# Stacks stored as rows of three parts, routing spread over the batches, and the expert blocks' bias and gelu on ScalarE

### What does this kernel compute?

```python
def _L1_ffn_ref(hidden_states, router_weight, router_bias, gate_up_proj, gate_up_proj_bias, down_proj, down_proj_bias):
    ...
    logits = x @ router_weight.T + router_bias
    topk_logits, topk_idx = jax.lax.top_k(logits, TOP_K)
    topk_w = jax.nn.softmax(topk_logits.astype(jnp.float32), axis=-1)
    combine = jnp.zeros((N, E), dtype=jnp.float32)
    combine = combine.at[jnp.arange(N)[:, None], topk_idx].set(topk_w)
    gate_up = jnp.einsum('nd,ejd->nej', x, gate_up_proj) + gate_up_proj_bias
    gate, up = jnp.split(gate_up, 2, axis=-1)
    gate = jnp.minimum(gate, SWIGLU_LIMIT)
    up = jnp.clip(up, -SWIGLU_LIMIT, SWIGLU_LIMIT)
    act = (up + 1.0) * gate * jax.nn.sigmoid(SWIGLU_ALPHA * gate)
    out = jnp.einsum('nei,edi->ned', act, down_proj) + down_proj_bias
    y = jnp.einsum('ned,ne->nd', out, combine.astype(out.dtype))
    return y.reshape(B, S, D)
...
    x = x + _L0_xattn_ref(_layernorm(x, axis=-1), ctx_1024, ctx_1024)
    x = x + _L0_ffn_ref(_layernorm(x, axis=-1), L0_ffn_kernel, L0_ffn_input_scale, L0_ffn_kernel_scale, L0_ffn_bias)
    x = x + _L1_xattn_ref(_layernorm(x, axis=-1), ctx_1024, L1_xattn_Wq, L1_xattn_Wkv, L1_xattn_Wproj, L1_xattn_bproj)
    x = x + _L1_ffn_ref(_layernorm(x, axis=-1), L1_ffn_router_weight, L1_ffn_router_bias, L1_ffn_gate_up_proj, L1_ffn_gate_up_proj_bias, L1_ffn_down_proj, L1_ffn_down_proj_bias)
```

### Which lines change?

In the first phase each of q and k is stored as rows of three parts (high twice and low once, in the order of the stack), so that a stack is loaded with 4 transfers in place of 12. The choice of experts and their shares are computed at the end of each batch inside the first phase for three of four batches, and in the second phase for the last one alone; the constants for it are loaded at the start. In the second phase the lists are made for one expert, one, two and four at a time, and the first gather follows the first list. Gelu and both biases are taken on ScalarE straight from the PSUM banks; VectorE cuts the up part and multiplies, with the gate's limit put on the gelu's result. The block's share and bias are picked by a one-hot product in place of a register. There are four gather buffers in place of three, the registers of blocks are loaded by 6 in place of 13, and ScalarE's order of steps within a block is another. The positions in ORDER are new throughout (left out here), as are the steps that lay the table of blocks.

```diff
+def choose_experts(dve, done, logit, before, tmp, chosen):
+
+    above, equal, rank, top, expo = tmp
+    square = lambda a: a.rearrange("p t (i j) -> p t i j", i=E)
+    this, other = logit[:, :, :, None].to_broadcast([P, T, E, E]), logit[:, :, None, :].to_broadcast([P, T, E, E])
+    dve.tensor_tensor(square(above), other, this, ALU.is_gt)
+    done(dve.tensor_tensor(square(equal), other, this, ALU.is_equal))
+    done(dve.tensor_tensor(equal, equal, before.rearrange("p i j -> p (i j)")[:, None, :].to_broadcast([P, T, E * E]), ALU.mult))
+    done(dve.tensor_tensor(above, above, equal, ALU.add))
+    done(dve.tensor_reduce(rank[:], square(above), AX.X, ALU.add))
+    done(dve.tensor_scalar(chosen.rearrange("p e t -> p t e"), rank[:], TOPK - 0.5, None, ALU.is_lt))
+    done(dve.tensor_reduce(top[:], logit, AX.X, ALU.max))
+    done(dve.tensor_tensor(expo[:], logit, top[:, :, None].to_broadcast([P, T, E]), ALU.subtract))
...
+    stack0_d = dram("stack0_d", (2, D, 3, S), F16)
+    stack1_d = dram("stack1_d", (2, D, 3, S), F16)
...
+            def high_and_low(stack, w, half, tile, done):
+
+                rows = stack[w].rearrange("(f p) j n -> f p j n", f=2)[half]
+                high = tile[0][:, half, None, :].to_broadcast([P, 2, S])
+                sp.dma_start(rows[:, 0:2] if w == 0 else rows[:, 0:3:2], high).then_inc(done, 16)
+                sp.dma_start(rows[:, 2 if w == 0 else 1], tile[1][:, half, :]).then_inc(done, 16)
+
+            def heads_of(stack, w, g, n, par):
+
+                return stack[w].rearrange("(g q r d) j n -> g r (d j) q n", g=n, r=2, d=HD)[g, par]
...
             def stack1(b, q):
                 sp.wait_ge(st1_out[q // 2], (b + 1) * 4 * 16)
                 need(sp, s_mm, b * 64 - 48 + q * 16)
-                for w, par, j, hl in to_stack():
-                    row = par * ROW + j * HD
-                    dst = (sq1 if w == 0 else kz1)[row:row + HD, q // 2, q % 2 * 2:q % 2 * 2 + 2]
-                    src = stack1_d[w, hl].rearrange("(f q r d) n -> f r d q n", f=QUADS, q=2, r=2)[q, par]
-                    sp.dma_start(dst, src).then_inc(st1_in[q], 16)
+                for w in range(2):
+                    for par in range(2):
+                        dst = (sq1 if w == 0 else kz1)[par * ROW:par * ROW + KR, q // 2, q % 2 * 2:q % 2 * 2 + 2]
+                        sp.dma_start(dst, heads_of(stack1_d, w, q, QUADS, par)).then_inc(st1_in[q], 16)
...
+            def choose(b, _):
+                dve.wait_ge(rt_ok, b + 1)
+                need(dve, weigh_step, b * WEIGH_STEPS)
+                done, count = counted(choose_step, b * CHOOSE_STEPS)
+                tiles_ = slice(b * T, (b + 1) * T)
+                choose_experts(dve, done, logit[:, tiles_, :], route_const["before"], tmp, chosen[:, :, tiles_])
+                assert count[0] == (b + 1) * CHOOSE_STEPS
...
-        GX = 3
+        GX = 4
         HOT = 4
...
+        GROUPS = ((0, 1), (1, 2), (2, 4), (4, E))
+        LAST = slice((B - 1) * T, B * T)
...
             def unit(n):
-                act.wait_ge(gate_ok, n + 1)
+                i, half = n // 2, n % 2
+                act.wait_ge(bias_put, i + 1)
+                act.wait_ge(gate_mm, n + 1)
                 need(act, prod_ok, n - 1)
-                act.activation(glu[:, n % 2, :], gate[:, n % 2, :], ACT.Gelu_apprx_sigmoid, scale=1 / WS).then_inc(glu_ok, 1)
+                for q in range(2):
+                    cols, it = slice(q * ROWS, (q + 1) * ROWS), 2 * half + q
+                    ins = act.activation(glu[:, half, cols], gu_ps[:, 2 * half, cols], ACT.Gelu_apprx_sigmoid,
+                                         bias=bias_now[:, i % 2, it:it + 1], scale=1 / WS)
+                ins.then_inc(glu_ok, 1)
+                act.wait_ge(up_mm, n + 1)
+                for q in range(2):
+                    cols, it = slice(q * ROWS, (q + 1) * ROWS), 2 * half + q
+                    ins = act.activation(up[:, half, cols], gu_ps[:, 2 * half + 1, cols], ACT.Identity,
+                                         bias=bias_now[:, i % 2, 4 + it:5 + it])
+                ins.then_inc(up_ok, 1)
+
+            def high_half(n):
                 act.wait_ge(prod_ok, n + 1)
                 need(act, dn_mm, n // 2 - 1)
                 act.activation(h16[0][:, n % 4].rearrange("p i r -> p (i r)"), prod[:, n % 2, :], ACT.Copy).then_inc(h_hi, 1)
...
             take_x(0)
+            unit(0)
+            high_half(0)
+            unit(1)
+            take_x(1)
+            high_half(1)
             for i in range(NB):
-                if i == 0:
-                    unit(0)
-                    unit(1)
-                    take_x(1)
                 if i + 1 < NB:
                     unit(2 * i + 2)
-                if i + 2 < NB:
-                    take_x(i + 2)
-                if i + 1 < NB:
+                    high_half(2 * i + 2)
                     unit(2 * i + 3)
+                    if i + 2 < NB:
+                        take_x(i + 2)
+                    high_half(2 * i + 3)
                 scale_y(i)
...
+            def low_one_hot(e):
                 need(dve, rows_mm, e - HOT + 1)
                 dve.tensor_tensor(low_hot[:, e % HOT], low_no[:], low16[:, e, None, :].to_broadcast([P, P, NT]),
                                   ALU.is_equal).then_inc(low_ok, 1)
...
+            def take_rows(g):
+                first, last = GROUPS[g]
+                dve.wait_ge(rows_mm, last)
+                dve.tensor_copy(rows[:, first * HI:last * HI], dn_ps[:, g % 2, first * HI:last * HI]).then_inc(rows_ok, 1)
+                dve.wait_ge(rows_ok, g + 1)
...
             def unit(n):
-                i, half = n // 2, n % 2
-                dve.wait_ge(gate_mm, n + 1)
-                need(dve, glu_ok, n - 1)
-                for q in range(2):
-                    cols, it = slice(q * ROWS, (q + 1) * ROWS), 2 * half + q
-                    ins = dve.tensor_scalar(gate[:, n % 2, cols], gu_ps[:, 2 * half, cols], bias_now[:, i % 2, it:it + 1], WS * LIMIT,
-                                            ALU.add, ALU.min)
-                ins.then_inc(gate_ok, 1)
-                dve.wait_ge(up_mm, n + 1)
-                for q in range(2):
-                    cols, it = slice(q * ROWS, (q + 1) * ROWS), 2 * half + q
-                    ins = dve.tensor_scalar(up[:, n % 2, cols], gu_ps[:, 2 * half + 1, cols], bias_now[:, i % 2, 4 + it:5 + it],
-                                            WS * (LIMIT + 1), ALU.add, ALU.min)
-                ins.then_inc(up_ok, 1)
                 dve.wait_ge(up_ok, n + 1)
+                dve.tensor_scalar(up[:, n % 2, :], up[:, n % 2, :], WS * (1 - LIMIT), WS * (1 + LIMIT), ALU.max, ALU.min).then_inc(up_cut, 1)
+                dve.wait_ge(up_cut, n + 1)
                 dve.wait_ge(glu_ok, n + 1)
                 need(dve, h_hi, n - 1)
                 need(dve, h_lo, n - 1)
-                dve.scalar_tensor_tensor(prod[:, n % 2, :], up[:, n % 2, :], WS * (1 - LIMIT), glu[:, n % 2, :],
-                                         ALU.max, ALU.mult).then_inc(prod_ok, 1)
+                dve.scalar_tensor_tensor(prod[:, n % 2, :], glu[:, n % 2, :], GLU_LIMIT, up[:, n % 2, :],
+                                         ALU.min, ALU.mult).then_inc(prod_ok, 1)
...
+            low_one_hot(0)
+            low_one_hot(1)
+            take_rows(0)
+            list_rows(0)
+            lay_table()
+            put_bias(0)
+            take_rows(1)
+            list_rows(1)
+            for e in range(2, E):
+                low_one_hot(e)
+            unit(0)
+            take_rows(2)
+            take_rows(3)
+            for i in range(2, GX + 1):
                 list_rows(i)
-            put_bias(0)
-            unit(0)
             unit(1)
             take_share(0)
             for i in range(NB):
                 if i + 1 < NB:
                     put_bias(i + 1)
                     unit(2 * i + 2)
+                    if i + GX + 1 < NB:
+                        list_rows(i + GX + 1)
                     take_share(i + 1)
-                    if i + GX < NB:
-                        list_rows(i + GX)
                     unit(2 * i + 3)
                 collect(i)
...
+            list_expert(0)
+            list_expert(1)
             pe.wait_ge(table_ok, 1)
+            look_up(1)
             turn_x(0)
+            list_expert(2)
+            list_expert(3)
             gate_up(0)
+            for e in range(4, E):
+                list_expert(e)
             turn_x(1)
             for i in range(NB):
                 if i + 1 < NB:
+                    look_up(i + 1)
...
-LOADS = 13
+LOADS = 6
 ROUND = 1.5 * 2.0 ** 23
-RT_SUB, RT_STEPS = 6, 11
+CHOSEN_STEP = 5
+GLU_LIMIT = LIMIT / (1.0 + math.exp(-1.702 * LIMIT))
```

More of the change, by code:

```diff
@@ L19 @@
 import concourse.bass as bass
+import math
 import numpy as np
@@ L52 @@
 WP = (GU + DN) // WSTEP
```

(85 more changed lines are left out.)

383 lines of the change are left out of this document (200 added, 183 removed), and 48 rows, old and new, of the table ORDER.

### What did one profiled run look like?

The page is one execution under the profiler, slowest core; times in us unless marked ns, Lnnn a source line. Parts: engine busy times, 40 slices in busy tenths (PEclk is TensorE's granted clock), DMA queues, the critical chain, the costliest instruction groups (busy, mean ns, idle before and its releaser), DMA issues. The chain is left out here.

```text
span 1093.9 us, 18426 instructions
## 1 busy us (share of the span) xinstructions
PE 784.3 (72%) x6136; PEld 497.2 (45%) x6136; DVE 677.0 (62%) x1274; ACT 421.4 (39%) x713; POOL 379.4 (35%) x339
## 2 busy tenths in 40 slices
PE   0673465688878889877888143988788887888874
PEld 0442232234234334322233032777667776777763
DVE  4536556876688678778862192665556655656563
ACT  1111301462446254756773102444334443344432
POOL 5004003000301000100100003577767777677775
PEclk9885666888689889986765656999999999999997
DMA  7311342022111321253450301233333233333333
GB/s 244 106 38 49 108 115 77 30 87 75 54 59 47 115 59 35 78 180 111 137 174 1 124 5 31 36 52 55 54 47 57 51 56 54 48 56 51 56 55 35
DMA packets 72008, 79.40 MB, mean 73 GB/s; under 512 B 14192, under 2 KB 65136, under 8 KB 71792
## 3 DMA queue, kind: packets, MB, share of 16 engines
q1 hardware_dynamic: 56944, 57.14, 16.7%
q0 software_dynamic: 14976, 21.10, 11.9%
HBM read 53.03 MB, written 25.17 MB: 71 GB/s over the span
## 5 line engine op out<-in xcount | busy, mean ns | idle before, releaser
L1481 PE MATMUL gu_ps<-xt,w 128*128 128x256 f16 x1872 | 213.7, 275 | 5.9 <-issue 3.0
L1481 PEld LDWEIGHTS gu_ps<-xt,w 128*128 x1872 | 184.3, 99 | 29.3 <-issue 6.6
L823 DVE TENSOR_REDUCE neg_max<-sc 128x2 f32<-128x1024 f32 x128 | 156.4, 1222 | 60.6 <-PE sc L1032 59.5
L617 ACT ACTIVATE p<-st 128x512 f32<-128x512 f32 x256 | 138.9, 597 | 101.3 <-PE st L1053 101.2
L1415 DVE SCALAR_TENSOR_TENSOR prod<-up,glu 128x512 f32<-128x512 f32 x78 | 77.4, 993 | 105.8 <-issue 104.3
L1263 POOL TENSOR_TENSOR h<-prod,h 128x512 f16<-128x512 f32 x78 | 110.9, 1430 | 70.8 <-ACT h L1220 70.8
L1270 POOL DMA_INDIRECT out<-y,block_rows x78 | 125.4, 1608 | 27.7 <-issue 24.7
L1493 PE MATMUL dn_ps<-w,h 128*128 x936 | 113.5, 280 | 1.1 <-POOL h L1263 1.1
L1257 POOL DMA_INDIRECT gx<-xr_d,block_rows x78 | 90.3, 1158 | 66.9 <-DVE block_rows L1385 48.8
L1493 PEld LDWEIGHTS dn_ps<-w,h 128*128 128x128 f16 x936 | 92.6, 101 | 13.5 <-issue 1.4
L1032 PE MATMUL sc<-kz,sq 48*128 48x512 f16 x256 | 62.7, 459 | 46.5 <-DVE neg_max L823 39.5
(11 more groups left out here) (191 smaller groups left out, 1041.5 us busy)
## 6 DMA issues: line engine op xcount, KB each, us to landing
stack_d<-t SPq DMA_DIRECT2D x32, 128.0 KB, 1.9
raw<-in_gate_up_t SPq DMA_DIRECT2D x4, 1024.0 KB, 5.0
raw_next<-in_gate_up_t SPq DMA_DIRECT2D x4, 1024.0 KB, 5.1
sq<-stack_d SPq DMA_DIRECT2D x48, 64.0 KB, 2.3
kz<-stack_d SPq DMA_DIRECT2D x48, 64.0 KB, 2.3
sq<-stack_d SPq DMA_DIRECT2D x96, 32.0 KB, 1.9
kz<-stack_d SPq DMA_DIRECT2D x96, 32.0 KB, 1.8
ctx_pad<-in_ctx SPq DMA_DIRECT2D x4, 512.0 KB, 4.0
```

Of the source, the lines that this page charges most:

```text
L617: act.activation(p32[:, n // 2 % RING, 2 * (n % 2) + i, :], st[:, i, :], ACT.Exp, scale=QSCALE).then_inc(s_exp, 1)
L823: dve.tensor_reduce(neg_max[:, qt, :, pair], sc[:], AX.X, ALU.max, negate=True).then_inc(m_max, 1)
L1481: ins = pe.matmul(gu_ps[:, 2 * half + g, q * ROWS:(q + 1) * ROWS], weights(i, wi, slice(col, col + P)), xt[:, i % 2, kd, xi, :], start=(j ...
```

### How long did it take before?

| what | value |
|---|---|
| time, median | 1088.47 us |
| the profiled execution's own time | 1095.68 us |
| its span | 1093.9 us |
| first phase | up to about 616 us of the span |
| end of the logits to the first gate matmul | 615.34 to 672.87 us |
| blocks | 672.87 us to the end |
| busy over the span | PE 72%, DVE 62%, ACT 39%, POOL 35% |
| granted TensorE clock, 450 to 580 us / 760 to 840 us | 0.76 / 0.98 |

### What was expected?

The prediction took a closed circle through the gather to bound the blocks, then GpSimd at 8.8 us. Blocks 38 us, routing 30 us and first phase 8 us sum to 76 us: 1088 to about 1012 us, between 978 and 1048 us.

### Did it help?

The kernel now needs 4.6% less time.

The changed kernel takes 1039.51 us, the median of 4 runs (1036.71 to 1044.73), against 1091.37 us for the kernel before on the same chip (the median of 4 runs, 1088.35 to 1097.62). The ratio is 0.9535, with a 95% interval of 0.9503 to 0.9566. The profiled execution took 1044.73 us, the slowest of the four.

What follows compares the result with a forecast made beforehand.

Steps and rivals of the forecast that it cites:

- The routing, forecast at 30 us: Ahead of the blocks: constants wait of 11.77 us, ranking, one-hot steps and register loads shrink or move, together about 30 us.
- The circle through the gather: In the blocks: gather, transpose, ScalarE copy, gelu, product, halves, next gather; a fourth buffer opens it, 38 us over 38 blocks.
- ScalarE gets more work, but VectorE less, and both stay below that: In the blocks: both engines stay below the bound of GpSimd at 8.8 us, with TensorE close behind at about 8.4 us.
- the 9.3 us a block: Expected block length with some stalls, down from 10.3 us: 1.0 us less for each of 38 blocks.
- The first phase, guessed at 8 us less: In the first phase: a third of the stack loads remain and the order is new, guessed to save 8 us.
- The strongest way to the other side: TensorE's clock granted 0.76 instead of 0.98: blocks lose 19 us, first phase some 20 us, time about 1097 us; slower chance 0.03.

### Why was the prediction right or wrong?

The prediction was 1012 us, between 978 and 1048 us, and the time was 1039.5 us. The direction and the range held; of the 76 us that it summed, 51 us came in the profiled executions. Of the 25 us that are missing, 16 us are in the blocks and 12 us in the first phase, while the routing gave 4 us more than forecast. The range held although two of its three terms missed.

**The main cause of the measured gain is two things.** The routing ahead of the blocks fell from 57.5 to 23.9 us, 33.6 us, because constants come earlier, three quarters of the ranking is done before, and the first gather follows two one-hot steps in place of eight (read from the rows; these parts were not run one by one). In all six profiles of kernels with the new routing this stretch took 23.6 to 24.0 us, in the two with the old one 57.1 and 57.5 us. And the fourth gather buffer opens the circle that bounded the blocks: put alone into the kernel before, it brought the time to 0.9696 of before, and the stretch of the blocks from 421.0 to 384.4 us. Taken out of the changed kernel alone, it left the time at 0.9692 of before, where the full change has 0.9535, and the blocks at 410.5 us in place of 399.2 us. So 11.3 us of the 21.8 us that the blocks gained hang on the buffer there; the rest comes with the other edits to the blocks, which were not taken apart.

**The routing, forecast at 30 us: right.** It gave 33.6 us, of which 4.8 us go back in the first two blocks, where the remaining lists are made.

**The circle through the gather, opened by a fourth buffer for 38 us: right as a mechanism.** The forecast took the steps from one gather over the low half on GpSimd to the next gather as a closed circle. Alone the buffer gave the blocks 36.6 us, and TensorE's waits of 60.1 us for rows vanished. But the changed kernel's blocks gained only 21.8 us: they are 14.8 us slower than those of the kernel before with four buffers.

**The step that failed is "ScalarE gets more work, but VectorE less, and both stay below that", and with it the 9.3 us a block.** A block takes 9.80 us on average, 9.67 us in the middle. In busy time both did stay below the 8.4 to 8.8 us that TensorE and GpSimd were said to need (about 6 us a block each); what failed is the step from there to the claim that they don't bound. No engine is over its budget: in 80 us TensorE is busy 70.46, GpSimd 64.07, ScalarE 49.63 and VectorE 48.89 us. What I missed is which memory VectorE reads. Before, the bias and limit steps read the matmul's result in PSUM (478 ns each). After, ScalarE writes it to SBUF, and VectorE cuts it there; the bias is picked there by a product of two SBUF operands. Those steps stand still while GpSimd runs its low half: the cut takes 0.43 us alone and up to 2.72 us, the pick 0.26 us and 2.69 us. ScalarE waits for their results in a circle (gelu, up part, cut, product, high half) of two rounds a block. The stops are 2.2 us a block, against 0.7 us before, where the product, with two SBUF operands, was the step that stopped.

That this is the cause is shown by runs that each leave a rival as it was. With the low half moved to VectorE, ScalarE's work and order unchanged, a block fell to 8.55 us, TensorE was busy 249.83 of 250 us, and the kernel took 994.3 us. With the low half left on GpSimd and the product read from PSUM, GpSimd did the same work with no idle time, a block fell to 8.85 us, and the kernel took 1006.1 us. With the copy of x put back to its earlier place, where TensorE's largest named wait should have ended, the kernel was slower, 1066.2 us. How much each single stop costs was not settled: leaving out the cut alone gave 9.08 us a block and 1012.4 us, as it both shortens the chain and moves the other steps out of the low half's way.

The Trainium skill, "SBUF — State Buffer", section "Who interferes with whom", says that a VectorE instruction with two SBUF inputs contends with a GpSimd instruction that reads SBUF, that one in a mode with two ports contends with GpSimd as well, and that one with at most one SBUF input outside those modes does not. The traces agree: the pick of the bias, with two SBUF inputs, took up to 2.69 us in place of 0.26 us beside a low half, while a sum of a PSUM and an SBUF operand took 0.69 us within one. Which mode the cut and the bias copy run in, no run here shows. The section also says that whichever starts first holds the ports for the whole instruction; here a cut recorded 0.71 us ahead of a low half waited for it all the same. But the starts recorded for GpSimd are rough, and GpSimd was within an add to the output when that cut began, so the trace does not settle this rule.

**The first phase, guessed at 8 us less: wrong.** It was 4.4 us longer in the profiled executions. With the changed first phase the last logits came between 612.5 and 623.1 us in six profiles, with the old one at 608.6 and 615.3 us, so no gain is seen. VectorE's busy time in the first 600 us rose from 401 to 410 us, as three batches' routing moved there. Whether the larger stack transfers gain anything under that was not tried, so why this term missed stays open.

**The strongest way to the other side, a lower clock for a fuller TensorE: it did not come.** The granted clock was 1.00 from 760 to 840 us in the changed kernel, and 1.00 also where TensorE was busy 249.83 of 250 us.

### What carries over to other kernels?

Before work is moved between engines, look at where each step's operands lie, not only at how long the steps are: a VectorE step that reads PSUM runs beside GpSimd's elementwise work, and its replacement that reads SBUF may not (here the cut, the pick of the bias and an SBUF copy did not; a reduction did). A row whose mean is far above its shortest instruction (997 against 426 ns here) is a wait written down as work; ask for the spread before taking a group's busy time as its cost. Where two engines hand to each other within a block, sum the chain with its waits, since all engines can stand well below the block's length, as they did here.

### What was not expected of the hardware?

A step of VectorE on 8 values, 0.18 us on average in the kernel before, took 2.66 us on average when its place fell beside GpSimd's two low halves. The stop runs to the end of both when they follow each other: 2.69 us at 813.81 us, against 2.82 us of low halves from 813.58 us. The adds to the output and the gathers, which GpSimd also issues, matter far less. With the low halves on VectorE and these left on GpSimd, no cut took over 0.68 us. Small steps can be held for a moment: a copy of row numbers took 0.36 us at 809.91 us, within a gather recorded from 809.26 to 810.30 us, and 0.17 us at 801.06 us.
